# Row maxima of sixteen heads turned, rounded and sent at once past the first batch, with new orders on every engine

**Profiler page.** How to read it: one execution, slowest core, us unless ns; L and a number is a source line. 1 busy time by engine, 2 the same in 40 slices (tenths; PEclk the granted TensorE clock), 3 DMA queues, 4 the chain that set the end, 5 groups by cost and what they waited for, 6 DMA issues and landing times.

```text
span 125.3 us, 2736 instructions; the slowest of 8 cores (124.0 to 125.3 us)
## 1 busy us (share of the span) xinstructions
PE 108.9 (87%) x879; PEld 81.7 (65%) x889; DVE 91.4 (73%) x303; ACT 69.0 (55%) x178; POOL 69.8 (56%) x79
## 2 busy tenths in 40 slices
PE   4997996989999999999999999999599899869200
PEld 1346575856568685878768987878488679439100
DVE  5354894599999644948786774969873589888981
ACT  4041351722059399478746848562988977742050
POOL 7999309900195939875753425489369954424000
PEclk9999999999999999999999999999999999999965
DMA  2999916443000530005300000000000001010002
GB/s 57 257 271 270 308 56 147 112 131 100 23 5 12 147 100 7 10 0 158 85 14 7 1 0 0 5 5 0 0 8 3 0 0 47 0 44 0 0 0 84
DMA packets 6032, 7.75 MB, mean 62 GB/s; under 512 B 657, under 2 KB 4865, under 8 KB 6018
## 3 DMA queue, kind: packets, MB, share of 16 engines
q1 hardware_dynamic: 5802, 7.38, 21.9%
q10 hardware_dynamic: 216, 0.20, 0.6%
HBM read 3.79 MB, written 0.52 MB: 34 GB/s over the span
## 4 chain that ended last, share of the span: by engine, by line
PE 54%; DVE 23%; POOL 11%; issue 6%; ACT 3%; DVEq 0%; POOLq 0%; ACTq 0%
DVE mx L1482 7%; PE bank L818 6%; PE bank L742 5%; PE bank L717 5%; PE bank L723 4%; PE bank L511 4%; PE bank L677 3%; PE bank L816 3%; PE bank L543 3%; DVE x_in L1576 3%; PE bank L674 2%; POOL rot_t L1884 2%; PE bank L746 2%; PE bank L579 2%; POOL q_in L1888 2%
## 5 line engine op out<-in xcount | busy, mean ns | idle before, releaser
L1482 DVE TENSOR_REDUCE mx<-bank 128x2 f32<-128x512 f32 (+1 forms) x48 | 30.5, 683 | 8.3 <-PE bank L680 5.0
L1132 ACT ACTIVATE shared<-bank 128x512 f32<-128x512 f32 x48 | 27.2, 598 | 11.3 <-PE bank L717 7.7
L1869 POOL TENSOR_SCALAR_AFFINE_SELECT shared<-shared 128x1024 f32<-128x1024 f32 x16 | 17.6, 1106 | 16.1 <-ACT shared L1132 16.1
L818 PE MATMUL bank<-w_hl,x_hl 128*128 128x256 f32 x96 | 15.6, 281 | 0.0
L677 PE MATMUL bank<-k_st,q_st 128*128 128x512 f32 x32 | 14.1, 459 | 0.0
L717 PE MATMUL bank<-q_st,k_st 128*128 128x256 f32 x64 | 14.1, 317 | 0.0
L818 PEld LDWEIGHTS bank<-w_hl,x_hl 128*128 128x128 f32 x96 | 13.6, 189 | 0.0
L1048 ACT ACTIVATE ve<-mv,eps_t 128x2 f32<-128x2 f32 x16 | 4.7, 295 | 13.9 <-DVE mv L1406 13.8
L742 PE MATMUL bank<-shared,v_aug 128*32 128x256 f32 x128 | 10.5, 391 | 0.0
L1848 POOL MEMSET k_st<- 128x4096 f32 x3 | 10.5, 3513 | 0.0
L816 PE MATMUL bank<-eb_st,ones_r 128*128 128x256 f32 x32 | 9.7, 304 | 0.7 <-POOL x_hl L1926 0.4
(11 more groups left out here) (151 smaller groups left out, 235.9 us busy)
## 6 DMA issues: line engine op xcount, KB each, us to landing
q_st<-hl SPq DMA_DIRECT2D x12, 128.0 KB
k_st<-hl SPq DMA_DIRECT2D x21, 64.0 KB
pack<-params SPq DMA_DIRECT2D x1, 716.0 KB, 11.3
pack<-params SPq DMA_DIRECT2D x1, 513.0 KB, 7.3
x_in<-x SPq DMA_DIRECT2D x2, 256.0 KB, 7.8
pack<-params SPq DMA_DIRECT2D x1, 512.0 KB, 11.8
out<-u_lin SPq DMA_DIRECT2D x4, 128.0 KB, 1.9
pack<-params SPq DMA_DIRECT2D x1, 449.0 KB, 9.4
```

The source lines that it names most:

```text
L818: last = mm(dst, x1_hl[b % 2][:, part, t * P:(t + 1) * P], w_hl[:, w_part, cols], start=False, stop=(part, w_part) == (0, 1))
L1132: run(dst, src, ACT.Exp, scale=SCALE)._wait_ge(b_ready.sem, b_ready.at(s, slot + 1)).then_inc(b_used.sem, 1)
L1482: vec.tensor_reduce(dst, src, AX.X, ALU.max)._wait_ge(a_ready.sem, a_ready.at(b, slot + 1)).then_inc(a_used.sem, 1)
L1869: gp.affine_select(out=blocks, in_=blocks, compare_op=ALU.is_ge, fill=0.0, base=0, pattern=[[0, 2 * G], [1, P]], channel_multiplier=-1)._w ...
```

**Starting point.**

- time, median of 3 runs: 126.93 us (126.72 to 127.0)
- profiled execution: time: 126.82 us
- its span, slowest core (all: 124.0 to 125.3): 125.3 us
- busy PE, DVE, ACT, POOL: 108.9, 91.4, 69.0, 69.8 us
- chain that ended last: PE 54%, DVE 23%, POOL 11%, issue 6%, ACT 3%
- first `maxima` starts, last one starts: 26.7, 87.9 us
- PE busy in 86 to 88, 88 to 90 us: 1.74, 0.82 of 2 us each
- PE busy in 98 to 100 us: 1.48 of 2 us
- DVE busy in 100 to 110, 110 to 118 us: 8.83 of 10, 7.08 of 8 us
- last matmul ends: before 118 us

**Reference program.**

```python
# x: [32, 256, 128]
# 1. linear attention, elu + 1 features, causal, then x = layernorm(x + attention)
# 2. for each sequence (16 heads of 8):
q, k = rope(x) @ Wq.T + bq, rope(x) @ Wk.T + bk
v = x @ Wv.T + bv
scores = einsum('bqhd,bkhd->bhqk', q, k) * scale, causal
ctx = einsum('bhqk,bkhd->bqhd', softmax(scores), v)
x1 = layer_norm(x + ctx @ Wo.T + bo, ln1)
gates = softmax(x1 @ gate_w.T + gate_b); the two best of 8 experts
moe = sum(gate * (x1 @ expert_w + expert_b))
y = layernorm(x + layer_norm(x1 + moe, ln2))
```

**Modification.** For batches 1 to 3 one call turns the maxima of all sixteen heads, one copy rounds them into `m_all`, two buffers in rotation, and one DMA sends them. Batch 0 keeps its halves. The first `b_unit` of a batch past the first waits for that one DMA. All engines get a new order of calls; the TensorE order is shown for its last third, the VectorE order for its end. The fillers before the main part stay six; those from fill_tail go from 18 to 16.

```diff
+        m_all = ring("m_all", 2, [H, T], F32R)
...
+        def maxima_count(b):
+            return 2 + b
...
+            def all_maxima_rows(b):
+                dst = bass.AP(q_st[b], 0, [[HID * HH * T, 2], [T, HH], [1, T]])
+                sp.dma_start(dst.bitcast(F32), m_all[b % 2][:, :].bitcast(F32))._wait_ge(
+                    m_ready.sem, maxima_count(b)).then_inc(m_all_landed.sem, 16)
...
+            def all_maxima_turned(b):
+                if b + 1 < NB:
+                    pe.wait_ge(v_stored.sem, v_stored.at(b + 1))
+                else:
+                    pe.wait_ge(m_ready.sem, maxima_count(b - 1))
+                for t in range(NT):
+                    last = nc.tensor.transpose(MA[0:H, t * P:(t + 1) * P], mx[b % 2][:, t, :], ident)
+                    if t == 0:
+                        last._wait_ge(a_used.sem, a_used.at(b))
+                last.then_inc(mT_ready.sem, 1)
...
             def b_unit(b, c, n):
...
-                if u % HALF == 0:
+                if b > 0 and u == 0:
+                    pe.wait_ge(m_all_landed.sem, m_all_landed.at(b - 1))
+                if b == 0 and u % HALF == 0:
                     hf = u // HALF
                     pe.wait_ge(m_landed[hf].sem, m_landed[hf].at(b))
...
+            def all_maxima_rounded(b):
+                if b >= 3:
+                    act.wait_ge(m_all_landed.sem, m_all_landed.at(b - 3))
+                run(m_all[b % 2][:, :], MA[0:H, 0:T], ACT.Copy)._wait_ge(
+                    mT_ready.sem, maxima_count(b)).then_inc(m_ready.sem, 1)
```

VectorE's order in the tail:

```diff
+            context(3, 0)
+            shift2(1)
+            context(3, 1)
             combine(2, 0)
-            context(3, 0)
-            context(3, 1)
-            statistics3(1)
-            moments3(1)
-            combine(2, 2)
             residual(3)
-            shift3(1)
             statistics1(3)
             moments1(3)
             last_center1()
             last_x1()
+            statistics3(1)
+            combine(2, 2)
+            moments3(1)
+            top_two(3)
+            shift3(1)
             total(2)
             statistics2(2)
             moments2(2)
-            top_two(3)
+            places(3)
             shift2(2)
-            places(3)
+            hits(3)
             gate_sum(3)
-            hits(3)
             gates(3)
```

More of the change, by code:

```diff
@@ L831, in _ @@
             lin_output(0, 1)
+            ones(1)
             lin_projections(1)
-            fill(3)
+            fill(2)
             inputs(0)
@@ L850, in _ @@
             a_unit(0, 1, 0)
+            values(1)
             a_unit(0, 1, 1)
-            values(1)
             a_unit(0, 1, 2)
@@ L862, in _ @@
             a_unit(1, 0, 1)
+            maxima_turned(0, 1)
+            a_unit(1, 0, 2)
             b_unit(0, 0, 0)
             b_unit(0, 0, 1)
-            maxima_turned(0, 1)
-            a_unit(1, 0, 2)
+            inputs(2)
             a_unit(1, 1, 0)
+            b_unit(0, 0, 2)
+            queries_keys(2)
             a_unit(1, 1, 1)
-            inputs(2)
-            b_unit(0, 0, 2)
+            b_unit(0, 1, 0)
+            b_unit(0, 1, 1)
             a_unit(1, 1, 2)
-            b_unit(0, 1, 0)
-            queries_keys(2)
-            b_unit(0, 1, 1)
+            a_unit(1, 2, 0)
             b_unit(0, 1, 2)
-            a_unit(1, 2, 0)
+            a_unit(1, 2, 1)
+            b_unit(0, 2, 0)
             weighted(0, 0)
-            a_unit(1, 2, 1)
             a_unit(1, 2, 2)
+            a_unit(1, 3, 0)
+            b_unit(0, 2, 1)
+            a_unit(1, 3, 1)
+            a_unit(1, 3, 2)
             values(2)
-            b_unit(0, 2, 0)
-            b_unit(0, 2, 1)
-            weighted(0, 1)
             b_unit(0, 2, 2)
             b_unit(0, 3, 0)
-            maxima_turned(1, 0)
-            a_unit(1, 3, 0)
-            a_unit(1, 3, 1)
+            weighted(0, 1)
             b_unit(0, 3, 1)
+            a_unit(2, 0, 0)
+            all_maxima_turned(1)
+            a_unit(2, 0, 1)
             b_unit(0, 3, 2)
+            inputs(3)
+            a_unit(2, 0, 2)
+            a_unit(2, 1, 0)
+            a_unit(2, 1, 1)
             weighted(0, 2)
-            a_unit(1, 3, 2)
-            a_unit(2, 0, 0)
             weighted(0, 3)
-            maxima_turned(1, 1)
-            a_unit(2, 0, 1)
-            a_unit(2, 0, 2)
+            a_unit(2, 1, 2)
+            queries_keys(3)
             by_token(0, 0)
@@ L901, in _ @@
             b_unit(1, 0, 1)
-            inputs(3)
-            a_unit(2, 1, 0)
+            a_unit(2, 2, 0)
+            context_turned(0)
             b_unit(1, 0, 2)
-            context_turned(0)
-            a_unit(2, 1, 1)
-            queries_keys(3)
+            values(3)
+            a_unit(2, 2, 1)
+            b_unit(1, 1, 0)
             output(0)
-            b_unit(1, 1, 0)
+            b_unit(1, 1, 1)
             weighted(1, 0)
-            b_unit(1, 1, 1)
             b_unit(1, 1, 2)
-            a_unit(2, 1, 2)
             b_unit(1, 2, 0)
[L915 to L924, removed]
             a_unit(2, 2, 2)
-            b_unit(1, 3, 2)
             a_unit(2, 3, 0)
@@ L929, in _ @@
             a_unit(2, 3, 2)
+            b_unit(1, 2, 1)
+            b_unit(1, 2, 2)
             a_unit(3, 0, 0)
+            a_unit(3, 0, 1)
+            all_maxima_turned(2)
+            weighted(1, 1)
+            b_unit(1, 3, 0)
+            b_unit(1, 3, 1)
+            a_unit(3, 0, 2)
+            a_unit(3, 1, 0)
+            x1_turned(0)
+            b_unit(1, 3, 2)
             weighted(1, 2)
+            logits(0)
+            a_unit(3, 1, 1)
+            a_unit(3, 1, 2)
+            b_unit(2, 0, 0)
             weighted(1, 3)
[L933 to L936, removed]
             b_unit(2, 0, 1)
-            experts(0, 0)
+            a_unit(3, 2, 0)
+            a_unit(3, 2, 1)
+            by_token(1, 0)
             b_unit(2, 0, 2)
             b_unit(2, 1, 0)
-            by_token(1, 0)
             by_token(1, 1)
+            experts(0, 0)
             b_unit(2, 1, 1)
             b_unit(2, 1, 2)
-            a_unit(3, 0, 2)
+            a_unit(3, 2, 2)
+            a_unit(3, 3, 0)
             context_turned(1)
             b_unit(2, 2, 0)
-            a_unit(3, 1, 0)
+            experts(0, 1)
+            a_unit(3, 3, 1)
+            a_unit(3, 3, 2)
+            weighted(2, 0)
             output(1)
+            all_maxima_turned(3)
             b_unit(2, 2, 1)
-            weighted(2, 0)
-            experts(0, 1)
             b_unit(2, 2, 2)
@@ L955, in _ @@
             b_unit(2, 3, 0)
-            a_unit(3, 1, 1)
-            a_unit(3, 1, 2)
+            b_unit(2, 3, 1)
             experts(0, 2)
[L959 to L962, removed]
             b_unit(2, 3, 2)
-            a_unit(3, 2, 2)
+            b_unit(3, 0, 0)
+            weighted(2, 2)
             x1_turned(1)
             experts(0, 3)
-            a_unit(3, 3, 0)
+            weighted(2, 3)
             logits(1)
-            weighted(2, 2)
@@ L970, in _ @@
-            weighted(2, 3)
-            b_unit(3, 0, 0)
-            a_unit(3, 3, 1)
             b_unit(3, 0, 1)
-            a_unit(3, 3, 2)
+            b_unit(3, 0, 2)
             by_token(2, 0)
+            b_unit(3, 1, 0)
             by_token(2, 1)
-            b_unit(3, 0, 2)
-            experts(1, 0)
+            b_unit(3, 1, 1)
+            b_unit(3, 1, 2)
             context_turned(2)
-            b_unit(3, 1, 0)
-            b_unit(3, 1, 1)
-            maxima_turned(3, 1)
+            weighted(3, 0)
@@ L983, in _ @@
             output(2)
[L984 to L987, removed]
             b_unit(3, 2, 0)
             b_unit(3, 2, 1)
+            weighted(3, 1)
+            b_unit(3, 2, 2)
+            b_unit(3, 3, 0)
+            experts(1, 0)
+            b_unit(3, 3, 1)
+            experts(1, 1)
+            x1_turned(2)
+            b_unit(3, 3, 2)
+            experts(1, 2)
             experts(1, 3)
-            b_unit(3, 2, 2)
-            x1_turned(2)
@@ L993, in _ @@
-            b_unit(3, 3, 0)
-            weighted(3, 1)
             logits(2)
[L996 to L999, removed]
             weighted(3, 2)
             weighted(3, 3)
-            experts(2, 1)
+            experts(2, 0)
             by_token(3, 0)
             by_token(3, 1)
+            experts(2, 1)
+            fill_tail(4)
+            context_turned(3)
+            fill_tail(2)
+            output(3)
             experts(2, 2)
-            context_turned(3)
@@ L1007, in _ @@
             experts(2, 3)
-            output(3)
-            fill_tail(11)
+            fill_tail(2)
             x1_turned(3)
-            fill_tail(2)
+            fill_tail(3)
             logits(3)
-            fill_tail(3)
+            fill_tail(5)
             experts(3, 0)
@@ L1228, in _ @@
             high_parts(1)
-            value_bias()
             root0(2)
             values(1)
+            value_bias()
             maxima_rounded(0, 0)
```

(205 more changed lines are left out.)

77 lines of the change are left out of this document (38 added, 39 removed).

**Effect.** The edit cost 3.4% of the run time.

The kernel after takes 131.18 us (median of 6 runs, 130.84 to 133.55) against 127.0 us before (median of 6, 126.72 to 127.81). The ratio is 1.0345 with a 95% interval of 1.0309 to 1.0382: about 4 us slower. Ratios here leave out runs that the chip disturbed, though medians and ranges contain them. The profiled execution took 130.84 us; its slowest core has a span of 129.3 us, against 125.3 us before.

What follows compares the result with a forecast made beforehand. TensorE was taken as the limit from 30 to 110 us, then batch 3's serial chain through a nearly full VectorE. Terms of -2.7, +1.5 and +0.3 us gave net -0.9, forecast 126.0 us, 8 in 10 between 124.3 and 127.4.

Steps and rivals of the forecast that it cites:

- TensorE bounds the middle of the kernel: From 30 to 110 us TensorE is the limit, idle about 3 us of 80, mostly at 86 to 90 and 98 to 100.
- The joined maxima save three turns of 0.22 us and three copies, and their wait is hidden: Batches 1 to 3: 0.66 us less on TensorE, three ScalarE copies of 0.36 us saved; other batches' work hides the wait.
- The order brings batch 3's last chain forward: TensorE's end: by_token(3, 0)'s inputs 1.6 us earlier, half the 86 to 90 stall 0.7, up to output(3) 0.4; -2.7 us.
- how soon VectorE takes the context up: Handover of batch 3's context from TensorE to VectorE: the prediction gave no delay and no size for it.
- The tail behind output(3) loses 1.8 us: VectorE's end: total(2), statistics2(2), moments2(2) move behind top_two(3), +1.5 us; overflow of the pause while TensorE turns x1, +0.3 us.
- The other side would be a wait of the second scores for all maxima: First b_unit of batches 2 and 3 waits 0.7 us once or twice, 86 stall unfilled: near 127.6 us; slower 0.23.

**Why the prediction was wrong.**

The prediction was 126.0 us, in a range of 124.3 to 127.4. The kernel after took 131.18 us against 127.0 before, ratio 1.0345 (1.0309 to 1.0382).

**The main cause** is that the new orders put one-time work on the experts' weights and bias beside the first routing (the choice of two experts for batch 0), where VectorE also had to deliver the row maxima that TensorE was waiting for. GpSimd's subtraction for the low parts of the experts' weights, 2.00 us, ran while VectorE did hits(0), the part of the routing that marks the chosen experts. Its last operation, an addition of 16 columns (`sel`), took 1.90 us in place of 0.17. The maxima behind it came late. TensorE stood still for 1.88 us at 69 us. Then its granted clock was 0.72 on every core from 70 to 76 us, down to 0.50 (1.2 GHz) from 72 to 74 on most of them, another 1.7 us by estimate. Together that is 3.6 us. With four such pieces moved into idle time of ScalarE, GpSimd and VectorE, and hits(0) behind two maxima, the kernel took 127.19 us, ratio to the kernel before 1.0040 (1.0008 to 1.0072). TensorE's order, the joined maxima and the tail were left as they were. This is called the repaired kernel below.

Step by step:

- *TensorE bounds the middle of the kernel.* Right up to about 90 us, and more than was taken from it: the long stall went into the time, and was followed by a lower clock. Behind that VectorE bounds it too, see below.
- *The joined maxima save three turns of 0.22 us and three copies, and their wait is hidden.* Right in kind: the turn of sixteen heads took 0.23 us, and no wait of TensorE of 0.2 us or more from 28 to 112 us is put down to these rows. With the halves put back in the new order the kernel took 131.48 us, ratio 1.0353 (1.0316 to 1.039) against 1.0345, a difference that is not resolved, so the size of the saving stays open.
- *The order brings batch 3's last chain forward: 1.6 us by work taken from in front of it, 0.7 us by half of TensorE's stall at 86 to 90 us filled, and 0.4 us on the way to output(3), 2.7 us in all.* **This is the step that failed.** In the profile after, TensorE starts by_token(3, 0), the turn that hands batch 3's context to VectorE, at 104.59 us against 103.34 before: 1.25 us later, where 2.3 us earlier was forecast. That difference of 3.6 us is about what the stall and the low clock took together. With the one-time work moved it starts at 100.65 us, 2.7 us earlier, so for TensorE's order by itself sign and size were right; the stall at 86 to 90 us is filled whole (TensorE busy 3.98 of 4 us, 2.56 before), not by half, though waits of 0.29, 0.63 and 0.30 us come up at 83, 91 and 98 us. The term that decided was missing: what the moves on ScalarE, GpSimd and VectorE in the middle of the kernel do to TensorE. The diff shows that expert_low, GpSimd's subtraction, went from behind causal(1, 0) to behind x1_low(0), and bias_low on VectorE to between gate_sum(0) and gates(0); the prediction has neither.
- A second term was put at nothing without a reason: *how soon VectorE takes the context up.* Before, the second half of it, context(3, 1), starts at 104.48 us, 1.14 us behind the start of by_token(3, 0). In the kernel after that is 107.14 us and 2.55 us behind, in the repaired kernel 103.20 us and 2.55 us behind: 1.4 us more in both. VectorE is still at batch 2's routing and batch 1's total and statistics there. Four small two-input operations of that routing, 0.17 to 0.18 us each before, take 0.40, 0.63, 0.50 and 0.56 us in the repaired kernel. So of TensorE's 2.7 us, 1.3 us reach the chain. This is read from the traces; no run moved these calls alone.
- *The tail behind output(3) loses 1.8 us, as total(2), statistics2(2) and moments2(2) move onto the last chain.* Right, and a little too large: from residual(3) to the end of batch 3's gates the kernel before takes 7.1 us (107.13 to 114.25), the kernel after 8.6 (109.57 to 118.17), the repaired kernel 8.6 (105.62 to 114.21). That is 1.5 us. From context(3, 1) to residual(3) both new kernels are 0.2 us faster than before, where 0.4 was forecast. In the repaired kernel this net loss of 1.2 to 1.3 us and the 1.3 us gained ahead of it cancel.
- *The other side would be a wait of the second scores for all maxima, 127.6 us.* The wait that came was of the first scores of batch 3, for a free bank, behind VectorE's routing. It was the wrong wait, and the time named for it was 3.6 us short.

Why single repairs brought little: with hits(0) alone behind two maxima the kernel took 130.48 us, ratio 1.0261 (1.0186 to 1.0337). The clock stayed full, but TensorE then waited 0.82 us for the bias row and 0.92 us for maxima behind it. With the high and low weights alone back at their old places it took 130.25 us, ratio 1.0239 (1.0196 to 1.0283): the addition took 0.18 us again, but a bias copy on ScalarE waited 1.91 us for a memset and TensorE 1.33 us behind it. With the four pieces moved and hits(0) left in place, two runs took 127.27 and 128.32 us and two more 130.85 and 130.98 us; TensorE's wait there was 0.25 us. Which share the slowed addition has by itself and which the queue in front of the maxima was not separated further; neither single repair brought the time back, and the second made stalls of its own.

The addition (`sel`, two inputs in SBUF) ended within 0.03 us of GpSimd's subtraction, and with hits(0) alone moved it was the comparison ahead of it (`hit`) that took 1.28 us and ended within 0.03 us of the subtraction. The Trainium skill, "SBUF — State Buffer", section "Who interferes with whom", states this as a rule: a VectorE instruction with two SBUF inputs contends with a GpSimd instruction that reads SBUF, the ports that they share are an exclusive lock, and the order of issue decides who is blocked; the trace agrees. In the same run two row maxima beside the subtraction took 1.27 us together, as elsewhere; the same section says that a row reduction (`tensor_reduce`) never contends on trn2, which agrees, though these have no input in SBUF at all.

On the slowest core the granted clock was 1.00 up to 70 us and 0.50 from 72 to 74 us, behind 1.88 us of standstill. The Trainium skill, "TensorE: Matmul & The Clock Gate", section "What's actually happening", gives the two levels, 1.2 and 2.4 GHz, and says that they follow how busy the array has been; this trace agrees.

**What to carry to other kernels.**

When every engine's order changes, price the moves of one-time work (casts, memsets, splits of weights) as carefully as those of the steady stages: look at what each of them now runs beside and what stands behind it in the same queue. In particular keep a long GpSimd operation away from small two-input VectorE operations that stand ahead of something TensorE waits for, and let the producer of that something go first. When one stall is removed, look for the next wait in the trace before judging the theory; here two single repairs gave about 1 us each, and the set gave 4. And when one engine's work comes forward, look at whether the engine behind it is free at the new time: 2.7 us gained on TensorE were 1.3 us on VectorE.

**What was unexpected in the hardware.**

- One standstill of 1.88 us on a TensorE that was otherwise nearly always busy was followed by a lower clock on all eight cores: 0.72 over 70 to 76 us on each, and from 72 to 74 us 0.50 on six, 0.57 and 0.61 on the other two. In the kernel before, a wait of 1.44 us at 88 us was followed by no fall at all.
- An operation of 16 columns, 0.17 us alone, took 1.90 us beside a GpSimd operation of 2.00 us: the price is what is left of the other's length, not a share of one's own.
- The sum of VectorE's busy time rose from 91.4 to 96.1 us with the same 303 instructions: busy time hides waiting of this kind, and the mean of one group shows it (four `sel`: 0.26 us before, 0.95 after, 2.8 us of the 4.7).
